# A mixture-of-experts scatter as one pass over two value parts, with the gates multiplied in on VectorE

### Which function is being tuned?

```python
S = jax.nn.softmax(x @ Wg, axis=-1)
G, I = jax.lax.top_k(jnp.swapaxes(S, 1, 2), k)
ex = jnp.take_along_axis(x[:, None], I[..., None], axis=2)
hmid = jax.nn.gelu(jnp.einsum('bekh,ehf->bekf', ex, W1) + b1[None, :, None, :], approximate=False)
out = jnp.einsum('bekf,efh->bekh', hmid, W2) + b2[None, :, None, :]
vals = G[..., None] * out
new_x = jnp.zeros_like(x).at[jnp.arange(b)[:, None, None], I].add(vals)
# the layer's result is h + new_x
```

### What does the change do?

GpSimd's matrices become plain one-hot (one comparison, no multiplication by the gate). VectorE multiplies the gates in when it takes the transposed results out of PSUM. ScalarE rounds that product to float32r (`E_vs[..., 0, :]`), and VectorE subtracts to make the rest (`E_vs[..., 1, :]`). TensorE scatters one step later, with float32r operands, both parts side by side as 256 columns of one matmul; VectorE then adds the two halves to `h` one after the other. The pipeline has one more step at its end. `E_PT` and `E_vs` move into memory of their own type that shares its place with earlier tiles.

```diff
-                b = t - 8
+                b = t - 9
...
-                        nc.gpsimd.tensor_scalar(E_PT[(r - 8) % 2][:, k, :], tokenrow[:, :], col[:, 0, k:k + 1],
-                                                col[:, 1, k:k + 1], ALU.is_equal, ALU.mult).then_inc(e_PT, 1)
+                        nc.gpsimd.tensor_scalar(E_PT[(r - 9) % 2][:, k, :], tokenrow[:, :], col[:, k:k + 1],
+                                                None, ALU.is_equal).then_inc(e_PT, 1)
...
-                b = t - 9
-                if is_live(b, N):
-                    pe.wait_ge(e_vt, b + 1)
+                b = t - 10
+                if is_live(b, N):
+                    s = (r - 10) % 2
+                    pe.wait_ge(e_vl, b + 1)
                     pe.wait_ge(e_PT, NB * (b + 1))
                     wait(pe, e_o, b)
                     for c in range(C):
                         for k in range(NB):
-                            last = mm(bank[7][0:P, c * D:(c + 1) * D], E_PT[(r - 9) % 2][:, k, c * P:(c + 1) * P], E_v[:, k, :],
+                            last = mm(bank[7][0:P, c * 2 * D:(c + 1) * 2 * D], E_PT[s][:, k, c * P:(c + 1) * P],
+                                      E_vs[s][:, k, :, :].rearrange("p w d -> p (w d)"),
                                       start=(k == 0), stop=(k == NB - 1))
...
                 if is_live(u, N):
                     gelu(0)
+                b = t - 9
+                if is_live(b, N):
+                    act.wait_ge(e_vt, b + 1)
+                    wait(act, e_O, b - 1)
+                    copy(E_vs[(r - 9) % 2][:, :, 0, :], E_v).then_inc(e_vh, 1)
...
                     dve.wait_ge(e_VT, b + 1)
-                    wait(dve, e_O, b)
-                    v.tensor_copy(E_v.rearrange("p n d -> p (n d)"), bank[6][:, 0:NB * D]).then_inc(e_vt, 1)
+                    wait(dve, e_vl, b)
+                    v.tensor_tensor(E_v, bank[6][:, 0:NB * D].rearrange("p (n d) -> p n d", n=NB),
+                                    slotcol[:, 1, b, :].unsqueeze(2).broadcast_to([128, NB, D]),
+                                    ALU.mult).then_inc(e_vt, 1)
...
                     down(0)
                 b = t - 9
                 if is_live(b, N):
+                    s = (r - 9) % 2
+                    dve.wait_ge(e_vh, b + 1)
+                    wait(dve, e_O, b - 1)
+                    v.tensor_tensor(E_vs[s][:, :, 1, :], E_v, E_vs[s][:, :, 0, :], ALU.subtract).then_inc(e_vl, 1)
+                b = t - 10
+                if is_live(b, N):
+                    part = bank[7][0:P, :].rearrange("p (c w d) -> p w c d", c=C, w=2)
                     dve.wait_ge(e_O, b + 1)
-                    v.tensor_tensor(h[:, b], bank[7][0:P, 0:C * D].rearrange("p (c d) -> p c d", c=C), h[:, b],
-                                    ALU.add).then_inc(e_o, 1)
+                    v.tensor_tensor(h[:, b], part[:, 0], h[:, b], ALU.add).then_inc(e_o1, 1)
+                    wait_apart(dve, e_o1, b + 1, c_set)
+                    v.tensor_tensor(h[:, b], part[:, 1], h[:, b], ALU.add).then_inc(e_o, 1)
                 if is_live(u, N):
                     down(1)
-            walk(dve, N, LEADE, UE, TAILE, phase_e)
+            walk(dve, N, LEADE, UE, TAILE + 1, phase_e)
```

More of the change, by code:

```diff
@@ L137, in audio_tower @@
             inv = early("inv", [NF, 2, TP])
+            wide = early("wide", [128, 64 * 256])
         E_P = [sb(f"E_P{s}", [P, C, E, K], F32R) for s in range(2)]
@@ L140, in audio_tower @@
         E_xl = [sb(f"E_xl{s}", [P, C, D], F32R) for s in range(2)]
-        sb("rest", [128, 3 * H * D + E * D + 2 * TP - 2 * C * E * K - 4 * C * D])
+        E_PT = [sb(f"E_PT{s}", [128, NB, TP], F32R) for s in range(2)]
+        E_vs = [sb(f"E_vs{s}", [128, NB, 2, D], F32R) for s in range(2)]
+        used = 2 * C * E * K + 4 * C * D + 2 * NB * TP + 4 * NB * D
+        early_words = 3 * H * D + E * D + 2 * TP
+        sb("rest", [128, early_words + 64 * 256 - used])
         h = sb("h", [P, N, C, D])
-        wide = sb("wide", [128, 64 * 256])
         narrow = sb("narrow", [128, 5600])
@@ L245, in audio_tower @@
         e_col = sem("e_col")
+        e_o1 = sem("e_o1")
         e_ix = [sem(f"e_ix{i}") for i in range(IXB)]
         t_own = [sem(f"t_own{i}") for i in range(2)]
-        (e_x, e_xh, e_xl, e_P, e_X, e_xe, e_PT, e_H, e_hm, e_V, e_v, e_VT, e_vt,
+        (e_x, e_xh, e_xl, e_P, e_X, e_xe, e_PT, e_H, e_hm, e_V, e_v, e_VT, e_vt, e_vh, e_vl,
          e_O, e_o) = [
             sem(s) for s in ("e_x e_xh e_xl e_P e_X e_xe e_PT e_H e_hm e_V e_v e_VT "
-                             "e_vt e_O e_o").split()]
+                             "e_vt e_vh e_vl e_O e_o").split()]
         e_out = [sem(f"e_out{i}") for i in range(2)]
@@ L372, in audio_tower @@
         T_gf = [piece(128, 2, KP) for _ in range(2)]
-        piece = carve(wide)
-        E_PT = [piece(128, NB, TP) for _ in range(2)]
+        piece = carve(wide, used - early_words)
         E_xe = [piece(D, E, Q4, K) for _ in range(2)]
@@ L380, in audio_tower @@
         E_ix = [piece(P, EK) for _ in range(IXB)]
-        E_col = [piece(128, 2, NB) for _ in range(2)]
+        E_col = [piece(128, NB) for _ in range(2)]
         E_hm = [piece(D, FC, Q4 * K) for _ in range(2)]
@@ L570, in phase_e @@
                     pool.wait_ge(t_slot, NG)
-                b = t - 8
+                b = t - 9
                 if is_live(b, N):
                     wait(pool, e_O, b - 1)
-                    col = E_col[(r - 8) % 2]
+                    col = E_col[(r - 9) % 2]
                     wait(pool, e_PT, NB * (b - 1))
-                    nc.gpsimd.tensor_copy(col, slotcol[:, :, b, :]).then_inc(e_col, 1)
+                    nc.gpsimd.tensor_copy(col, slotcol[:, 0, b, :]).then_inc(e_col, 1)
                     wait_apart(pool, e_col, b + 1, c_set)
                     for k in range(NB):
-                        nc.gpsimd.tensor_scalar(E_PT[(r - 8) % 2][:, k, :], tokenrow[:, :], col[:, 0, k:k + 1],
-                                                col[:, 1, k:k + 1], ALU.is_equal, ALU.mult).then_inc(e_PT, 1)
-            walk(pool, N, LEADE, UE, 8, phase_e)
+                        nc.gpsimd.tensor_scalar(E_PT[(r - 9) % 2][:, k, :], tokenrow[:, :], col[:, k:k + 1],
+                                                None, ALU.is_equal).then_inc(e_PT, 1)
+            walk(pool, N, LEADE, UE, 9, phase_e)
         @block.tensor
@@ L940, in phase_e @@
                     down(1)
-            walk(pe, N, LEADE, UE, TAILE, phase_e)
+            walk(pe, N, LEADE, UE, TAILE + 1, phase_e)
         @block.scalar
```

### Where does the old version spend its time?

How to read it: one execution, slowest core, us unless ns; L and a number is a source line. 1 busy time by engine, 2 the same in 40 slices (tenths; PEclk the granted TensorE clock), 3 DMA queues, 4 the chain that set the end, 5 groups by cost and what they waited for, 6 DMA issues and landing times.

```text
span 1707.0 us, 41081 instructions
## 1 busy us (share of the span) xinstructions
PE 1537.3 (90%) x9745; PEld 1279.9 (75%) x9745; DVE 1369.6 (80%) x5491; ACT 928.7 (54%) x2498; POOL 1163.8 (68%) x2066
## 2 busy tenths in 40 slices
PE   5999999999899989999999888888149999999997
PEld 4999999999788865555555567777138888888886
DVE  4999999999799959999999979999955656666552
ACT  1655655656577746667666667777024333433331
POOL 2777677676588846777777777776025777777777
PEclk8999999999999979999999999999559999999999
DMA  3211011010000000000000000000011111111100
GB/s 88 90 30 31 28 30 31 27 32 23 1 1 0 0 1 1 0 0 0 0 0 0 0 2 0 0 0 0 2 63 53 56 55 56 54 57 55 55 28 26
DMA packets 58428, 41.69 MB, mean 24 GB/s; under 512 B 3938, under 2 KB 57867, under 8 KB 58380
## 3 DMA queue, kind: packets, MB, share of 16 engines
q1 hardware_dynamic: 57304, 40.76, 7.6%
q10 hardware_dynamic: 1076, 0.37, 0.1%
HBM read 32.90 MB, written 8.22 MB: 24 GB/s over the span
## 4 chain that ended last, share of the span: by engine, by line
PE 66%; DVE 18%; issue 6%; ACT 4%; POOL 3%; DVEq 1%; DMA 1%; ACTq 0%; POOLq 0%; SPq 0%
PE bank L674 7%; PE bank L642 7%; PE bank L934 6%; PE bank L900 6%; PE bank L908 5%; PE bank L775 4%; PE bank L922 4%; PE bank L660 3%; PE bank L664 3%; PE bank L684 3%; PE bank L727 3%; ACT narrow L1064 3%; PE bank L782 2%; DVE wvo L1466 2%; DVE wide L1249 2%
## 5 line engine op out<-in xcount | busy, mean ns | idle before, releaser
L579 POOL TENSOR_SCALAR wide<-tokenrow,narrow 128x248 f32<-128x248 f32 x256 | 312.9, 1235 | 10.7 <-POOL narrow L576 9.1
L1140 ACT ACTIVATE narrow<-bank,cols 128x244 f32<-128x244 f32 x256 | 104.8, 460 | 249.2 <-PE bank L900 249.2
L1064 ACT ACTIVATE narrow<-bank,narrow 124x128 f32<-124x128 f32 x512 | 146.2, 374 | 110.3 <-PE bank L782 110.3
L1643 DVE TENSOR_SCALAR wide<-bank,cols 128x244 f32<-128x244 f32 x128 | 60.6, 473 | 163.3 <-PE bank L908 162.0
L775 PE MATMUL bank<-wx,narrow 128*124 128x512 f32 x256 | 127.9, 622 | 26.8 <-DVE wvo L1466 26.8
L674 PEld LDWEIGHTS bank<-wide 128*124 128x124 f32 x1024 | 123.1, 189 | 34.1 <-issue 29.3
L509 POOL TENSOR_TENSOR wide<-wide,narrow 124x512 f32<-124x512 f32 x128 | 130.4, 1040 | 9.2 <-DVE narrow L1291 9.2
L934 PEld LDWEIGHTS bank<-narrow,wide 128*124 128x124 f32 x1024 | 123.0, 189 | 8.6 <-DVE narrow L1626 3.8
L934 PE MATMUL bank<-narrow,wide 128*124 128x128 f32 x1024 | 124.2, 275 | 5.6 <-POOL wide L579 4.0
L674 PE MATMUL bank<-wide 128*124 128x128 f32 x1024 | 124.3, 275 | 4.3 <-ACT wide L977 4.3
L642 PE MATMUL bank<-wide 128*124 128x128 f32 x1024 | 124.0, 275 | 4.6 <-DVE wx L1226 4.6
(11 more groups left out here) (234 smaller groups left out, 4484.6 us busy)
## 6 DMA issues: line engine op xcount, KB each, us to landing
narrow<-idxrows SPq DMA_DIRECT2D x64, 236.4 KB
wide<-in_x_dram SPq DMA_DIRECT2D x64, 64.0 KB
wide<-in_x_dram SPq DMA_DIRECT2D x64, 62.0 KB
out_dram<-h SPq DMA_DIRECT2D x64, 62.0 KB
wide<-in_x_dram SPq DMA_DIRECT2D x64, 61.5 KB
out_dram<-h SPq DMA_DIRECT2D x64, 61.5 KB
w<-in_L_ffn_W_dram SPq DMA_DIRECT2D x1, 1024.0 KB
wide<-in_L_ffn_beta_w_dram SPq DMA_DIRECT2D x1, 512.0 KB
```

The source lines that it names most:

```text
L579: nc.gpsimd.tensor_scalar(E_PT[(r - 8) % 2][:, k, :], tokenrow[:, :], col[:, 0, k:k + 1], col[:, 1, k:k + 1], ALU.is_equal, ALU.mult).then ...
L1064: last = fn(C_t[:, c, e, :], bank[4 + 2 * c][0:P, e * D:(e + 1) * D], ACT.Copy, scale=C_c[s][:, c, E // 2 + e:E // 2 + e + 1])
L1140: fn(E_hm[k][:, f, :], bank[3 + k][:, f * Q4 * K:(f + 1) * Q4 * K], ACT.Gelu, bias=b1col[:, e0 + k, f:f + 1], scale=1.0).then_inc(e_hm, 1)
```

### How long did it take before?

| | |
|---|---|
| time, median of 3 runs | 1707.67 us (1705.99 to 1707.81) |
| profiled execution: its time, its span | 1708.81 us, 1707.0 us |
| busy over the span: PE, PEld, DVE, ACT, POOL | 1537.3, 1279.9, 1369.6, 928.7, 1163.8 us |
| busy in 1450 to 1650 us (`phase_e` in steady state): PE, PEld, DVE, ACT, POOL | 196.02, 176.01, 124.32, 74.92, 152.55 us of 200 |
| granted TensorE clock in 1450 to 1650 us | 1.00 |
| scatter matmuls (L934) in that stretch | 480 instructions, 57.3 us as recorded (overlapping) |

### What was expected?

A last-layer loop of VectorE's 2.85 us, gather, up block, scatter and down block was to bound it: mean near 6.65 us, 0.1 above before, some 6 us over 60 steps, less 2 or 3; 1711 us, range 1688 to 1728.

### Did it help?

The edit hardly moved the run time (+0.25%).

The changed kernel takes 1711.86 us (median of 12 runs, 1710.98 to 1713.74) against 1707.68 us of the kernel before in the same comparison; the ratio is 1.0025, 95% interval 1.0016 to 1.0034. It is slower by about 4 us. The profiled execution took 1711.26 us, its span is 1708.5 us.

What follows compares the result with a forecast made beforehand.

Steps and rivals of the forecast that it cites:

- saving on TensorE: Scatter in the last layer: eight float32r matmuls of 256 columns take about 0.93 us instead of 1.75, 0.82 less a step.
- VectorE's added work: Between first down block's eviction and next gather's low part: subtraction about 0.7 us, second addition 0.41, about 1.15 more with wait.
- plain step: Last-layer step of the changed kernel: 2.85 us of VectorE, then gather, up block, scatter, down block, restart; about 6.4 us.
- every fourth: Last-layer step whose transposes wait up to 2.4 us for VectorE's evictions, transposes and up block following: about 7.4 us.
- stretch on VectorE: From first down block's eviction to the low part for the next gather: 1.66 us becomes 2.85, and the gather waits.
- restart: TensorE starting again after a wait in the last layer's new loop: some 0.1 us.
- step before: Last-layer step of the kernel before: TensorE sets the pace, 6.36 us without a stall, mean about 6.55.
- the end of the pipeline: Behind the last layer's steady steps: a shorter end may give 2 or 3 us back.
- ScalarE's copy and GpSimd's comparison: Last layer: ScalarE's extra copy and GpSimd's shorter comparison stay off the loop that sets the time; no size given.
- The way to the other side: Subtraction and additions run shorter or overlap, TensorE keeps half of its 0.82 us: about 1682 us; faster given 0.35.

### Why was the prediction right?

It said 1711 us, by a saving on TensorE that VectorE's added work turns into a wait. That is what happened, at 1711.86 us. The mechanism was right; that the number came so close is in part luck, as two of its terms were too small and cancelled.

**The saving is there and lies on the path: right.** The forecast gave the scatter 0.93 us instead of 1.75, by the rate of the float32r gather. It took 0.95. With the scatter alone put back to float32 the kernel took 1760.84 us, so the shorter scatter is worth 49 us. The Trainium skill, in "FP8 and Floating Point Precision", section "TensorE Precision Notes", says that true float32 goes through the array in four passes and reduced float32 reads the value cut short. If the value cut short takes one pass, which the page does not state, that is a factor of four. The traces come near it: a float32 product over 128 columns took two instructions of 0.109 us (1.75 us for sixteen), a float32r product over 256 columns 0.118 us (0.95 us for eight): 1.7 against 0.46 ns a column, a factor of 3.7.

**VectorE's added work takes it back, by its place: right, and the main cause.** From the end of a step's first down block to the end of the low part for the next gather VectorE needed 1.68 us before, less than the 2.1 us in which TensorE got to that gather by itself (down block 0.83, transposes 0.44, up block 0.82). The subtraction (0.68 us) and the second addition (0.42 us), whose records overlap a little with their neighbours', made it 2.67 us, and TensorE waits: it was busy for 196 of 200 us of steady steps before and for 170 after. Three runs show that this place sets the time: with the second addition left out the kernel took 1685.02 us, with the subtraction left out 1684.31 us, and with all instructions kept but those three moved behind the low part 1686.13 us. Each is 25 to 28 us less than 1711.86. That moving was enough, without taking work away, rules out VectorE's total as the cause; it is busy 134.67 us of 200. The Trainium skill, in "Perfetto Trace Analysis", section "Identifying the Most-Contended Engine", takes the engine of highest occupancy as the one to optimise first, and judges TensorE by its useful arithmetic and the busy share of its weight loads. In the kernel before the trace agrees that this is TensorE: its weight loads were busy for 176 of 200 us, GpSimd for 153, VectorE for 124. In the changed kernel the rule still names TensorE (weight loads 148 us, VectorE 135), but no engine is full, and the time is set by a loop that passes from one to the other.

**The sizes: two terms too small, in opposite directions.** The forecast had a plain step of 6.4 us, every fourth of 7.4 and a mean of 6.65, 0.1 above the 6.55 that it gave the kernel before: some 6 us over the layer. Measured were 6.65 us, 7.38 to 7.45 and a mean of 6.84 in the middle of the layer, against a measured 6.66 before: 9.1 us over 54 steps. The stretch on VectorE was even 0.18 us shorter than the forecast 2.85 (whose parts add up to 2.81); what was mis-sized was the restart, put at 0.1 us. The gather begins 0.24 us after the low part ends, and takes 1.12 us instead of 0.89, so the handover costs 0.47 us. With these the plain step adds up: 2.67 + 0.24 + 1.12 + 0.82 + 0.95 + 0.84 = 6.64 us.

The step before was too small in the forecast for a related reason: VectorE already held the gather a little. The forecast took the gather's 0.89 us from a step in which the transposes had waited. In the three steps of four between, the gather took 0.97 to 1.09 us in the chain, and its first weight load started about 0.22 us after the end of the low part, as it does in the changed kernel. One such step of the kernel before (two lines of its timeline, then one of its chain of waits):

```profile
1456.85 0.45 DVE L1616 TENSOR_TENSOR E_xl<-narrow,E_xh 124x256 fp32r<-124x256 f32 x1
...
1457.52 0.19 PEld L922 LDWEIGHTS bank<-E_P,E_xh 124*128 124x128 f32 x1 [0.21 <-issue]
```

```profile
1457.69 0.98 PE bank L922 x4
```

So the 1.68 us of VectorE were not quite hidden below the 2.1: there was no slack left for added work.

The forecast also gave 2 or 3 us back at the end of the pipeline. The part behind the last low part became 4.46 us shorter and the first steps 1.45 us: 5.9 us together. Of the first steps it is the one between the 9th and the 10th low part, 5.76 us instead of 7.16, which has no scatter any more because the scatters come one step later. At the end, four steps without a gather became 2.3 us shorter together, GpSimd's last eight matrices 2.3 (0.99 us each on average instead of 1.24), the last scatter 2.4 and the one before it 0.4; ScalarE's copy, the subtraction and the second addition, which are waited for there, took 2.9 back. The last scatter is luck: it took 1.20 us at a granted clock of 1.00 and, in the kernel before, 3.58 us at 0.55, mostly the lower of the clock's two levels (1.2 GHz). TensorE had stood idle for 2.5 us before it in both, and why only one fell is not shown.

```profile
1699.19 3.58 PE bank L934 x16
```

```profile
1702.62 1.20 PE bank L939 x8
```

**ScalarE's copy and GpSimd's comparison stay off the loop: right in the steady steps.** Neither is in the chain of a steady step of the changed kernel. With the gates alone moved to VectorE, without the split, the kernel took 1703.74 us, some 5 us less than the kernel before, mostly at the end, where GpSimd's matrices are waited for. About 2 us of it came in the steady steps: beside the shorter GpSimd instructions the low part took 416 ns instead of 463, and the gather follows it there.

**The way to the other side, half of TensorE's saving kept: not met.** The forecast named one way to a faster kernel, the subtraction and the additions overlapping or running shorter. They ran at the lengths that the kernel before had shown for such shapes. The time forecast for it, 1682 us, is close to what the kernel took without one of the two or with all three moved, 1684 to 1686 us.

What stays open: how fast the changed kernel could get with a better order. Moving the three instructions opened a second loop of 6.2 us, in which the scatter waits for the additions of the sequence before; no order without either wait was tried.

### What carries over to other kernels?

Before an engine that sets the pace is relieved, add up the loop that passes through the other engines: what the saving adds there counts by its place between two hand-overs, not by the engine's total. Here 1 us on VectorE between an eviction and the operand of the next matmul undid 0.8 us saved on TensorE, while the same instructions elsewhere let the kernel gain 22 us on the kernel before. And once an engine waits where it used to run on, count the hand-over as well: here it cost nearly half a microsecond a turn. Take the parts of a step from several steps, too: the gather's 0.89 us was that of one step in four.

### What did the runs show of the hardware?

**A gather that had to wait cost more than the wait.** Released by VectorE, its first matmul started 0.24 us after the end of the low part by the chain, and the four matmuls took 1.12 us when TensorE had stood idle. Where the release came early they took 0.89: there the first matmul is recorded from 0.34 us before the end of the up block (1450.97 against 1451.31 us in the kernel before), so a part of it is hidden. Where the release came only just in time, in three steps of four of the kernel before, they took 0.97 to 1.09 without any idle time in the chain. The ends of matmuls are modelled in these records.

**VectorE's instructions on SBUF became shorter when GpSimd's did.** The kernel before and the one with the gates alone run the same low parts, normalisations and one-hot matrices on VectorE; GpSimd's matrices went from a comparison and a multiplication to a comparison alone. Groups of 1450 to 1650 us, first the kernel before, then the gates alone:

```profile
L579 POOL TENSOR_SCALAR wide<-tokenrow,narrow 128x248 f32<-128x248 f32 x121 | 148.3, 1239 | 5.5 <-POOL narrow L576 5.5
...
L1249 DVE TENSOR_SCALAR narrow<-h,X_mean,X_rstd 124x128 f32 x60 | 24.6, 449 | 0.0
...
L1616 DVE TENSOR_TENSOR E_xl<-narrow,E_xh 124x256 fp32r<-124x256 f32 x31 | 14.3, 463 | 0.0
L1651 DVE TENSOR_TENSOR h<-bank,h 124x256 f32 x30 | 12.4, 413 | 0.0
```

```profile
L579 POOL TENSOR_SCALAR wide<-tokenrow,narrow 128x248 f32<-128x248 f32 x122 | 116.5, 971 | 5.4 <-POOL narrow L576 5.4
...
L1249 DVE TENSOR_SCALAR narrow<-h,X_mean,X_rstd 124x128 f32 x60 | 17.7, 358 | 0.0
L1616 DVE TENSOR_TENSOR E_xl<-narrow,E_xh 124x256 fp32r<-124x256 f32 x31 | 12.9, 416 | 0.0
L1653 DVE TENSOR_TENSOR h<-bank,h 124x256 f32 x30 | 12.4, 415 | 0.0
```

The normalisation fell from 449 to 358 ns and the low part from 463 to 416, while the addition that reads PSUM stayed at 413 and 415. The two runs differ in nothing that VectorE's first two instructions do, but VectorE's eviction changed as well, so the pair alone does not single GpSimd out. Within the changed kernel, in 1450 to 1600 us, the one-hot matrices on VectorE (L1645) that ran with no GpSimd instruction beside them took 454 to 470 ns (28 of 44), those that partly ran beside one 694 to 706. So GpSimd's neighbourhood can lengthen them, but it does not always: with the subtraction left out, 18 that ran wholly beside GpSimd's took 456 to 460. Which resource they share was not measured. In that same run the low part grew to 561 ns beside GpSimd instructions of 939 ns (1450 to 1600 us), so it probably also matters when the two meet; that was not followed up.
